# Audio tower: 128-row operands, z in f16 halves, mixing spread over the last attention units, casts and low halves moved between engines

## The edit

1. Products over fewer than 128 rows now take 128: the bias and ones operands have 128 rows instead of 33 (the rest of them zero), and the b parts' low halves are kept twice over 128 rows, against the whole `YS` or `XS`.
2. z is kept in f16 halves too (ZH, ZL), and so are the q, k, v and output projections (MH, ML, JH, JL). z itself is made on VectorE for two groups and on ScalarE for one. The weights' high halves are cast on ScalarE and their low halves made on GpSimd near the convolutions' end. A product of z is now three f16 products.
3. The turn of the query weights comes at unit 6 instead of 8. Mixing is cut in halves of six heads: group 0's at units 9 and 10, group 1's at unit 11; group 2's comes after the units as before.
4. In the experts the cast to the high half goes from VectorE to ScalarE, and the last two low halves from VectorE to GpSimd. Of the ranking, the pairwise comparison follows the second expert's product, the rest the third's, and the first sum follows that at once.

```diff
-BROWS = 33
+BROWS = 128
+LOW_ROW = 32
-QT_AT, QW_AT, QL_AT, MIX_AT, OVER_AT = 8, 9, 9, 11, 11
+QT_AT, QW_AT, QL_AT = 6, 7, 7
+MIX_AT = {9: ((0, 0),), 10: ((0, 1),), 11: ((1, 0), (1, 1))}
+OVER_AT = 10
+Z_HIGH = (("z_v", 2), ("z_a", 1), ("z_v", 4))
...
+            def times_z(g, o, tokens, high, low, begins=True):
+                pe.wait_ge(S[Z_HIGH[g][0]], Z_HIGH[g][1])
+                nc.tensor.matmul(o, ZH[:, tokens], high, start=begins, stop=False)
+                nc.tensor.matmul(o, ZH[:, tokens], low, start=False, stop=False)
+                pe.wait_ge(S["z_low"], g + 1)
+                nc.tensor.matmul(o, ZL[:, tokens], high, start=False, stop=False)
...
-                    nc.tensor.matmul(o, z[:, g_cols(g)], M[:, cols], start=True, stop=False)
+                    times_z(g, o, g_cols(g), MH[:, cols], ML[:, cols])
                     nc.tensor.matmul(o, ones[:], bias[:, cols], start=False, stop=True).then_inc(S["qkv"], 1)
...
-            def mix(g):
+            def mix(g, part):
...
-                for h in range(HEADS):
+                for h in range(part * HEADS // 2, (part + 1) * HEADS // 2):
...
-                nc.tensor.matmul(o, XS[0:D2, c], wt["wobl"][:], start=False, stop=False)
                 pe.wait_ge(S["ot_l"], 2 * (g + 1))
+                nc.tensor.matmul(o, XS[:, c], wt["wobl"][:], start=False, stop=False)
...
-                last = nc.tensor.matmul(o, YS[0:D2, c], wt["gatebl"][:], start=False, stop=True)
+                last = nc.tensor.matmul(o, YS[:, c], wt["gatebl"][:], start=False, stop=True)
...
-                    nc.tensor.matmul(o, wt[w + "bl"][:, e, :], YS[0:D2, :], start=False, stop=True).then_inc(S[done], 1)
+                    nc.tensor.matmul(o, wt[w + "bl"][:, e, :], YS[:], start=False, stop=True).then_inc(S[done], 1)
...
-            for g in range(GROUPS):
-                act.wait_ge(S["fl_e"], g + 1)
-                A(z[:, g_cols(g)], B[FINAL_BANKS[g]][:, 0:TOK], ACT.Identity, scale=gain_s[:, 7:8], bias=gains[:, 15:16]).then_inc(S["z"], 1)
+            act.wait_ge(S["fl_e"], 2)
+            for dst in (ZH, z):
+                A(dst[:, g_cols(1)], B[FINAL_BANKS[1]][:, 0:TOK], ACT.Identity, scale=gain_s[:, 7:8], bias=gains[:, 15:16]).then_inc(S["z_a"], 1)
...
                 A(sl[n % 2][:], B[n % 2][:, 0:NTOK], ACT.Silu).then_inc(S["silu"], 1)
+                act.wait_ge(S["gated"], n + 1)
+                A(UH[:, n, :], U[n % 2][:], ACT.Copy).then_inc(S["hid_high"], 1)
...
+            made = 0
+            for g in (0, 2):
+                dve.wait_ge(S["fl_e"], g + 1)
+                v.tensor_scalar(z[:, g_cols(g)], B[FINAL_BANKS[g]][:, 0:TOK], gain_s[:, 7:8], gains[:, 15:16], ALU.mult, ALU.add).then_inc(S["z_v"], 1)
+                dve.wait_ge(S["z_v"], made + 1)
+                v.tensor_copy(ZH[:, g_cols(g)], z[:, g_cols(g)]).then_inc(S["z_v"], 1)
+                made += 2
+                if g:
+                    dve.wait_ge(S["z_a"], 2)
+                    v.tensor_tensor(ZL[:, g_cols(1)], z[:, g_cols(1)], ZH[:, g_cols(1)], ALU.subtract).then_inc(S["z_low"], 1)
+                dve.wait_ge(S["z_v"], made)
+                v.tensor_tensor(ZL[:, g_cols(g)], z[:, g_cols(g)], ZH[:, g_cols(g)], ALU.subtract).then_inc(S["z_low"], 1)
...
-                dve.wait_ge(S["gated"], n + 1)
-                v.tensor_copy(UH[:, n, :], U[n % 2][:]).then_inc(S["hid_high"], 1)
-                if n in VECTOR_UL:
-                    dve.wait_ge(S["hid_high"], n + 1)
-                    v.tensor_tensor(UL[:, n, :], U[n % 2][:], UH[:, n, :], ALU.subtract).then_inc(S["hid_low_v"], 1)
...
+            gated(1)
             before(em[:], ek[:], EXPERTS, order, (more, same))
-            gated(1)
+            gated(2)
             chained(v.tensor_scalar(ek[:], ek[:], 1.5, None, ALU.is_lt))
...
-            for n in range(2, NFE):
+            add_expert(0)
+            for n in range(3, NFE):
                 gated(n)
                 add_expert(n - 2)
```

More of the change, by code:

```diff
@@ L211, in conv_tower @@
 def conv_tower(nc, d, keep):
-    lasting, gain_s, WH, WL, H5, M, bias, ones, wt, loads, splits = keep
+    lasting, gain_s, WH, WL, H5, (MH, ML), (JH, JL), bias, ones, wt, loads, splits = keep
     ident, gains = lasting[:, 0:128], lasting[:, 128:144]
@@ L254, in conv_tower @@
         pbc = sb("proj_b_centred", [1, D])
+        M = sb("proj_qkv", [128, 3 * D])
         PT1 = sb("proj_turned1", [128, 128])
@@ L299, in conv_tower @@
         qkv_made = sem("proj_qkv_made")
+        qkv_kept = sem("proj_qkv_kept")
+        qkv_high = sem("proj_qkv_high_done")
+        proj_high = sem("proj_high_done")
         bias_cleared = sem("bias_buffers_cleared")
@@ L974, in centre_projection @@
                     yield
-                out_bias, low = slice(3 * D, 5 * D), slice(32, BROWS)
+                out_bias, low = slice(3 * D, 5 * D), slice(LOW_ROW, LOW_ROW + 1)
                 chained(nc.vector.tensor_copy(bias[:, out_bias], wt["out_bias"][:]))
@@ L1015, in _ @@
             finish(UNIT[G3, 0], n)
-            low = slice(32, BROWS)
+            low = slice(LOW_ROW, LOW_ROW + 1)
             dve.wait_ge(bias_rounded, 2)
@@ L1078, in keep_projection @@
                 for dst, src in ((PT1[:], join_turns[:, 0:128]), (PT2[:], join_turns[0:D2, 128:256]),
-                                 (PB1[:, 0:BROWS:32], join_turns[:, 256:257].to_broadcast([128, 2])),
-                                 (PB2[:, 0:BROWS:32], join_turns[0:D2, 257:258].to_broadcast([D2, 2]))):
+                                 (PB1[:, 0:LOW_ROW + 1:LOW_ROW], join_turns[:, 256:257].to_broadcast([128, 2])),
+                                 (PB2[:, 0:LOW_ROW + 1:LOW_ROW], join_turns[0:D2, 257:258].to_broadcast([D2, 2]))):
                     nc.scalar.activation(dst, src, ACT.Copy).then_inc(proj_k, 1)
@@ L1096, in _ @@
                     act.wait_ge(qkv_made, 1)
-                    nc.scalar.activation(M[:, 0:D], join_q, ACT.Copy)
+                    nc.scalar.activation(M[:, 0:D], join_q, ACT.Copy).then_inc(qkv_kept, 1)
+                    nc.scalar.activation(MH[:, 0:D], join_q, ACT.Copy).then_inc(qkv_high, 1)
                     act.wait_ge(qkv_made, 2)
@@ L1102, in _ @@
                     act.wait_ge(qkv_made, 4)
-                    nc.scalar.activation(M[:, D:3 * D], join_kv, ACT.Copy)
+                    nc.scalar.activation(M[:, D:3 * D], join_kv, ACT.Copy).then_inc(qkv_kept, 1)
+                    nc.scalar.activation(MH[:, D:3 * D], join_kv, ACT.Copy).then_inc(qkv_high, 1)
+                    act.wait_ge(join_in, 16 * JOIN_LOADS)
+                    nc.scalar.activation(JH[:], wt["proj"][:], ACT.Copy).then_inc(proj_high, 1)
         second = slice(TAPS[1], TAPS[1] + TAPS[2])
@@ L1161, in _ @@
                     _, hi, lo = splits[k]
-                    p = lo.shape[0]
                     pool.wait_ge(split_high, k + 1)
-                    nc.gpsimd.tensor_tensor(lo[:], raw[k][0:p], hi[0:p], ALU.subtract)
+                    nc.gpsimd.tensor_tensor(lo[:], raw[k][:], hi[:], ALU.subtract)
+            pool.wait_ge(qkv_kept, 2)
+            pool.wait_ge(qkv_high, 2)
+            nc.gpsimd.tensor_tensor(ML[:], M[:], MH[:], ALU.subtract)
+            pool.wait_ge(join_in, 16 * JOIN_LOADS)
+            pool.wait_ge(proj_high, 1)
+            nc.gpsimd.tensor_tensor(JL[:], wt["proj"][:], JH[:], ALU.subtract)
 D = 192
@@ L1216, in out_banks @@
     return (1, 3) if n == NFE - 1 else ((4, 5), (6, 7))[n % 2]
-VECTOR_UL = (NFE - 2, NFE - 1)
-TOKEN_SIGNALS = ("tiny y6 t6 e6 h6 fl_in fl_t fl_e z pj h0 r2 padded qkv v_s k_s q_s mask vn_f vn vn_h vn_r v_split p_high p_high_a p_low kt kt_s qt qb vt vt_s vv ex "
-                 "s0 s0in ex0 p0t p0_high p0_low av o ot ot_s ot_l op xn yt yh yl gate sig f1 f3 silu gated hid_high hid_low hid_low_v fo acc square v_raw vt_v").split()
+TOKEN_SIGNALS = ("z_low z_v z_a tiny y6 t6 e6 h6 fl_in fl_t fl_e z pj h0 r2 padded qkv v_s k_s q_s mask vn_f vn vn_h vn_r v_split p_high p_high_a p_low kt kt_s qt qb vt vt_s vv ex "
+                 "s0 s0in ex0 p0t p0_high p0_low av o ot ot_s ot_l op xn yt yh yl gate sig f1 f3 silu gated hid_high hid_low fo acc square v_raw vt_v").split()
 def tokens_part(nc, keep, wt, out, S, link, out_left):
-    lasting, gain_s, WH, WL, H5, M, bias, ones = keep
+    lasting, gain_s, WH, WL, H5, (MH, ML), (JH, JL), bias, ones = keep
     ident, gains = lasting[:, 0:128], lasting[:, 128:144]
@@ L1239, in tokens_part @@
         z = sb("z", [128, NTOK])
+        ZH = sb("z_high", [128, NTOK], f16)
+        ZL = sb("z_low", [128, NTOK], f16)
         h0 = sb("resid", [TOK, GROUPS, D])
@@ L1309, in wait_hidden_low @@
         def wait_hidden_low(eng, n):
-            if n in VECTOR_UL:
-                eng.wait_ge(S["hid_low_v"], VECTOR_UL.index(n) + 1)
-            else:
-                eng.wait_ge(S["hid_low"], n + 1)
+            eng.wait_ge(S["hid_low"], n + 1)
         def pair(banks, g):
@@ L1354, in _ @@
```

(47 more changed lines are left out.)

## The computation

```python
z = layernorm(h)                       # 128 channels a token
h = z @ proj_w + proj_b                # 192
x = layernorm(h)
q, k, v = split(x @ w_qkv.T)           # 12 heads of 16
vn = v / norm(v)
out0 = softmax(q[:1] @ k.T * scale) @ v          # the first position of each sequence
outv = softmax(vn[1:] @ vn.T * scale) @ v        # all others
h = h + concat(out0, outv) @ w_proj.T + b_proj
x = layernorm(h)
s = sigmoid(x @ gate.T)                # top 2 of 8 experts out of the top 2 of 4 groups
y = sum_e cw[e] * (silu(x @ w1[e].T) * (x @ w3[e].T)) @ w2[e].T
out = h + y + shared_expert(x)
```

## Where the time went without the edit

| | |
|---|---|
| median of 3 runs | 272.88 us (271.83 to 274.86) |
| the profiled execution's own time | 273.42 us |
| its span, slowest core | 271.6 us (cores: 267.1 to 271.6) |
| mean granted TensorE clock by core | 0.948 to 0.975 |
| TensorE (PE) busy | 246.5 us, 91% |
| VectorE (DVE) busy | 213.6 us, 79% |
| ScalarE (ACT) busy | 152.3 us, 56% |
| GpSimd (POOL) busy | 135.7 us, 50% |

### Its profile

The page is one execution under the profiler, slowest core; times in us unless marked ns, Lnnn a source line. Parts: engine busy times, 40 slices in busy tenths (PEclk is TensorE's granted clock), DMA queues, the critical chain, the costliest instruction groups (busy, mean ns, idle before and its releaser), DMA issues. The chain is left out here.

```text
span 271.6 us, 7038 instructions; the slowest of 8 cores (267.1 to 271.6 us)
## 1 busy us (share of the span) xinstructions
PE 246.5 (91%) x2646; PEld 181.8 (67%) x2646; DVE 213.6 (79%) x728; ACT 152.3 (56%) x286; POOL 135.7 (50%) x158
## 2 busy tenths in 40 slices
PE   7899988899899999999979987998999887889993
PEld 2436866896899989899969976554445655435552
DVE  2686869999898898899848998876576787769966
ACT  2145369289758949868995553844023977152120
POOL 1515149548949858886895653758510400002510
PEclk9675899999999999999999999999999995799999
DMA  4600023012014003101600000000000000000001
GB/s 108 161 18 2 14 64 90 14 58 96 4 51 128 2 26 99 33 6 49 187 0 4 4 2 0 2 1 0 2 0 0 4 0 5 0 2 0 2 0 45
DMA packets 7455, 8.72 MB, mean 32 GB/s; under 512 B 1904, under 2 KB 6108, under 8 KB 7420
## 3 DMA queue, kind: packets, MB, share of 16 engines
q1 hardware_dynamic: 7226, 8.11, 10.6%
q10 hardware_dynamic: 194, 0.16, 0.3%
HBM read 6.61 MB, written 0.29 MB: 25 GB/s over the span
## 5 line engine op out<-in xcount | busy, mean ns | idle before, releaser
L415 POOL TENSOR_TENSOR act<-gelu,act 128x512 f16<-128x512 f32 (+2 forms) x91 | 96.1, 1063 | 51.4 <-ACT act L379 40.1
L580 PE MATMUL Y<-conv_w_high,act 128*128 128x128 f16 x1104 | 105.5, 221 | 5.2 <-POOL act L415 4.8
L580 PE MATMUL Y<-conv_w_low,act 128*128 128x128 f16 x552 | 97.6, 221 | 0.0
L580 PEld LDWEIGHTS Y<-conv_w_high,act 128*128 128x128 f16 x1104 | 88.8, 99 | 9.4 <-POOL act L415 6.8
L1047 ACT ACTIVATE gelu<-E,ident_and_gains,gain_scaled 128x512 f32<-128x512 f32 (+2 forms) x91 | 68.5, 758 | 47.3 <-PE E L622 30.1
L580 PEld LDWEIGHTS Y<-conv_w_low,act 128*128 128x128 f16 x552 | 54.7, 99 | 4.2 <-issue 0.9
L379 ACT ACTIVATE act<-gelu 128x512 f16<-128x512 f32 (+2 forms) x81 | 48.8, 610 | 0.7 <-POOL act L407 0.6
L834 DVE BATCH_NORM_STATS2 stats<-Y 128x6 f32<-128x256 f32 x96 | 36.4, 419 | 7.5 <-PE Y L580 7.1
L850 DVE TENSOR_TENSOR scaled<-Y,rsqrt_g 128x512 f32<-128x512 f32 (+3 forms) x49 | 30.6, 658 | 0.8
L602 PE MATMUL E<-ident_and_gains,scaled 128*128 128x128 f32 x186 | 28.7, 276 | 2.4 <-DVE scaled L850 2.2
L602 PEld LDWEIGHTS E<-ident_and_gains,scaled 128*128 128x128 f32 x186 | 20.6, 141 | 6.9 <-DVE scaled L850 4.7
(11 more groups left out here) (366 smaller groups left out, 429.4 us busy)
## 6 DMA issues: line engine op xcount, KB each, us to landing
windows_stacked<-windows_high_low SPq DMA_DIRECT2D x33, 40.0 KB
raw<-in_w SPq DMA_DIRECT2D x6, 192.0 KB, 2.7
raw<-in_w SPq DMA_DIRECT2D x12, 96.0 KB, 2.7
windows<-in_x SPq DMA_DIRECT2D x22, 40.0 KB
raw<-in_w SPq DMA_DIRECT2D x3, 288.0 KB, 3.5
conv_w<-in_wconv SPq DMA_DIRECT2D x1, 640.0 KB, 5.7
conv_w<-in_wconv SPq DMA_DIRECT2D x2, 192.0 KB, 4.2
w_qkv<-in_wqkv SPq DMA_DIRECT2D x1, 288.0 KB
```

The lines of the kernel that those rows point to most:

```text
L415: ins = ops.tensor_tensor(act_cols(layer, 1, col, cols, s), gelu_place(u, n)[:, c:c + cols], act_cols(layer, 0, col, cols, s), ALU.subtract)
L580: last = nc.tensor.matmul(Y[YPAIR[g]][:, n, :], src[:, part, c:c + 255:2], wt_part[:, w + tap, :], start=(k == 0), stop=(k == 3 * taps - 1))
```

## Timing with the edit

The edit saved 0.96% of the run time.

The kernel with the change took 271.65 us (median of 20 runs, 269.51 to 273.03), the kernel before 274.31 us in the same comparison (20 runs); the ratio is 0.9904, 95% interval 0.988 to 0.9927. It is faster, by 2.7 us, where 6.5 us were forecast. The profiled execution took 271.74 us, its slowest core spans 269.9 us.

The account below looks back on a forecast made before the run. TensorE was taken to bound the experts, ScalarE and VectorE the attention units, short engine chains the rest. Gains of 4.3 + 1.0 + 0.6 + 0.9 = 6.8 us, some 0.3 us lost, gave 266.4 us (263.6 to 269.4).

Parts of the forecast that it names:

- The row count costs about 0.22 us a change: Experts: products over 64 rows slow themselves and the next; 128 rows everywhere give back 3.9 us over 18 groups.
- Casts and low halves off the tail: Last sums: moving VectorE's casts and a low half to ScalarE and GpSimd saves 0.9 us, less 0.5 us for a wait.
- Experts and tail together: Experts and last sums: row-count gain plus tail gain, less the third expert's wait, 4.3 us in all.
- Gate and output projection: The gate's three groups and the output projection's three: about 1 us more gained.
- Projections 0.6 us: Projections: products 2 us shorter until the statistics, but VectorE's z and ScalarE's squares leave only 0.6 us counted.
- Mixing under the last units: Mixing: the second group's 36 products, moved under the last attention units, take 0.9 us off, waits included.
- The clock as the way to the other side: Experts: idler TensorE could lower the clock earlier, 24 us becoming 34, kernel 276 us; slower by over 1%: chance 0.03.
- all but some 0.3 us of it kept: Whole kernel: of the summed 6.8 us gain, only some 0.3 us would be lost.

## Afterwards

### Why the prediction was wrong

The forecast was 266.4 us, 6.5 us faster, and the measured gain was 2.7 us (ratio 0.9904, 0.988 to 0.9927). The direction was right, and the time lies outside the range of 263.6 to 269.4 us. The forecast was taken off the 272.88 us of three runs of the kernel before, and 20 runs of it in the comparison gave 274.31; that is 1.4 us of the miss and not all of it, as the measured ratio of 272.88 us is 270.3 us.

**The main cause.** The change gained 6.3 us over the stages that got shorter and lost 3.6 us in two others: the turns of keys, queries and values (5.93 to 7.78 us, mean of eight cores) and the attention units (12.26 to 14.03 us). The turns lost it to TensorE's clock. TensorE finishes the projections 3.1 us sooner; the 128-row operands alone make it 2.8 us, as the 12 bias products no longer change the row count. VectorE's chain to the attention scale, on which the keys wait, ends only 0.7 us sooner. The difference became a pause on TensorE (0.58 us before, 2.97 us after), and on all eight cores the granted clock fell in it or within 2.2 us of its end, from 1.00 to 0.50. Four runs show it:

- with nothing but the 128-row operands in the kernel before, the pause was 2.86 us, the clock fell on every core, the turns took 8.31 us, and the kernel was at 0.995 of the time before;
- with 21 products of unused result in that pause of that kernel the clock held on every core, the turns took 6.01 instead of 8.31 us, and the ratio was 0.982;
- with 22 such products in the changed kernel the turns took 6.02 instead of 7.78 us, the sum of the stages fell by 1.9 us, and the ratio went from 0.990 to 0.977;
- with z back in f32 and the rest of the change kept the pause was 2.86 us and the clock fell all the same.

Of what the units lost, 1.4 us is the work moved into them, as said below; on two of the eight cores the low clock reached into them as well (15.7 instead of 13.5 us).

Two kernels that differ by the filled pause alone stand at 0.50 and 1.00 from 212 to 216 us on core 5. The runs show this much of the clock; by what rule it falls and comes back they do not show.

Point by point:

- *The row count costs about 0.22 us a change, 3.9 us in the experts.* The price was right: each group of five products went from 1.02 to 0.81 us. With the 128-row operands alone the experts gained 2.5 us, and there VectorE was the next bound. With the casts moved off VectorE as well they gained 3.7 us, 3.5 on the seven cores whose clock was full in both kernels.
- *Casts and low halves off the tail, 0.9 us, less 0.5 us for a wait of the third expert's output.* The tail gave 0.85 us; TensorE shows no wait in the experts after the change. Experts and tail together were forecast at 4.3 us and gave 4.5.
- *Gate and output projection, 1 us.* The gate's stage gave 0.43 us, the output projection 0.06. In the kernel with the 128 rows alone the latter gave 0.3 us; in the changed one it runs under the second low stretch of the clock on nearly its whole length.
- *Projections 0.6 us, as z on VectorE and the squares hold the stage back.* Measured 0.68 us. (The step counts eight VectorE operations for z; there are seven.) But the step missed its own consequence. It counted 2 us that TensorE would finish sooner (it was 3.1) and gave all but 0.6 us of them no value, as they lay off the path. They had a price: they became a pause ahead of 5.9 us of turns that TensorE does bind.
- *Mixing under the last units, 0.9 us gained.* This had the wrong sign. Mixing behind the units did get shorter, by 0.61 us, but the units got 1.4 us longer on cores with the same clock (12.04 to 13.47 us). The forecast took TensorE's idle time between the units as free, and gave the earlier turn of the query weights no price. The scores of the next unit stand in the same queue. Behind the turn, which waited 1.8 us for its operand, they cost ScalarE 0.95 us; behind the halves of mixing another 0.6 us. With the turn and the mixing put back where they were and the pause filled, the sum of the stages fell by another 1.4 us, and that kernel took 268.5 us (ratio 0.974).
- *The clock as the way to the other side.* It was named, laid to the f16 products, and priced at 10 us in the experts. It came on every core of the profiled execution, and on every core of the three other kernels that kept the pause; the 128-row operands alone open a pause of 2.86 of the 2.97 us; it cost 1.85 us in the turns; and the experts ran at full clock, because the clock was back at 1.00 on all cores by 239.0 us, on each before its experts began.

The failed steps are thus two: "all but some 0.3 us of it kept", which left the low clock ahead of the units out of the sum (1.85 us in the turns), and the 0.9 us for mixing (measured: a loss of 0.8 us, 1.4 us in the units less 0.6 us behind them).

What stays open: on some cores of the changed kernel the first low stretch lasted 3.4 us and on others 13.7 us, and with the 128 rows alone 27.3 us on three cores. No run took that apart. Nor does a run tell how long a pause between 0.6 and 2.9 us may be before the clock falls. The low stretch in the units was not removed either: every kernel here is at 0.50 somewhere between 217 and 243 us.

### What to carry to other kernels

Where work on TensorE is shortened and another engine's chain still ends the stage, look at what TensorE does in the time it gets: here 2.4 us of added waiting brought the clock down ahead of a stage that TensorE bound, and cost 1.85 us there. Products whose results nobody reads, put into that wait, paid for themselves (ratio 0.990 to 0.977). Work moved into an engine's idle time stands ahead of what is queued behind it, with all its own waits: here the turn that waited 1.8 us for its operand kept ScalarE waiting 0.95 us for the next scores. Before such work is counted as free, ask which operand it waits for and who waits for the next item.

### What the runs showed of the hardware

- A product over fewer rows than its neighbours cost about 0.11 us on itself and 0.11 us on the one behind it (384 columns, f16, 0.27 instead of 0.16 us each), and about 0.23 us for each of 12 bias products of 33 rows among products of 128, the product behind included. At 128 rows these were gone.
- With TensorE's pause at 0.58 us, and at none, the clock held through the turns on all cores; at 2.86 and 2.97 us it fell to 0.50 on every core of four kernels.
- How long the clock then stayed at 0.50 differed from core to core in one execution of the same instructions: 3.4 to 13.7 us in the changed kernel, 3.4 to 27.3 us with the 128 rows alone.
